# Splitting the expert weights beside the last feed-forward tiles, straight into place, instead of during the scan by way of HBM

## What was changed

The expert pieces are no longer split in chunks 1 to 3 and nothing of them is stored. Instead they are fetched as f32 once the first two chunks' rows of `R` are stored, into eight stages that lie in those rows. In each of the twelve end steps 0 to 11 four pieces are split, straight into their places in `WR`: ACT copies each high part, POOL subtracts the even low parts and DVE the odd ones. The first piece waits for the scan's end, piece 30 and on for the last projections' buffers. DVE's and POOL's subtractions stand ahead of the routing in each step. The inputs of the feed-forward tiles move on POOL too: three come together in step 3 and six in step 4.

```diff
@@ -54,6 +54,9 @@
 GT = 4
 PIECES = E * 6
 SHARED = 8
+NSTAGE, PER_STEP = 8, 4
+ORDER = [e * 6 + k for e in (3, 4, 5, 6, 7, 0, 1, 2) for k in range(6)]
+LATE = 30
 NH = 3
 PW = 2 * FF
 NBUF = 8
@@ -103,7 +106,6 @@
         xs = nc.dram_tensor("xs", [NT * P, D], F32, kind="Internal").ap()
         xr = nc.dram_tensor("xr", [NT * P, D], F32, kind="Internal").ap()
         crows = nc.dram_tensor("crows", [NC * B * NS, CH], F32, kind="Internal").ap()
-        wsp = nc.dram_tensor("wsp", [P, PIECES * PW], BF16, kind="Internal").ap()
 
 
         R = sb("R", [P, NT, D])
@@ -197,7 +199,6 @@
         hs = carve(NH, CH)
         g = carve(2, CH)
         raw = carve(2, FF)
-        cut = [yb[:, :, :].rearrange("p a d -> p (a d)").bitcast(BF16), carve(FF).bitcast(BF16)]
         assert at[0] <= E * EW
         z = sg[:, :, :].rearrange("p u (b d) -> p u b d", b=B)
         zT = av[:, :, :].rearrange("p u (b k r) -> p u b k r", b=B, k=KD)
...
@@ -246,6 +247,9 @@
         def batch(u):
             return u % U // TPC
 
+        def flat2(ap):
+            return ap.rearrange("p t d -> p (t d)")
+
         def Rt(c, u):
             return flat(R[:, bass.ds(tok(c, u), 1), :])
 
@@ -272,11 +276,7 @@
 
         def piece(c, j):
 
-            if c == 0:
-                return j // 3 if j % 3 == 2 else None
-            if j % 3 != 2:
-                return SHARED + (c - 1) * 2 * U + j // 3 * 2 + j % 3
-            return None
+            return j // 3 if c == 0 and j % 3 == 2 else None
 
         def raw_of(n):
 
@@ -284,24 +284,36 @@
             if n < KD * 2:
                 k, half = divmod(n, 2)
                 return dst, (sgW, suW)[half][k * P:(k + 1) * P, :]
-            if n < SHARED:
-                k = (n - KD * 2) // B
-                return dst.rearrange("p (k n) -> p k n", k=2), sdW[k * 2 * P:(k + 1) * 2 * P, :].rearrange("(k p) n -> p k n", p=P)
-            e, k = divmod(n - SHARED, 6)
+            k = (n - KD * 2) // B
+            return dst.rearrange("p (k n) -> p k n", k=2), sdW[k * 2 * P:(k + 1) * 2 * P, :].rearrange("(k p) n -> p k n", p=P)
+
+        def parts_of(n):
+
+            if n < KD * 2:
+                return wgu(WSh, *divmod(n, 2)), wgu(WSl, *divmod(n, 2))
+            k, b = divmod(n - KD * 2, B)
+            lo = KD * 2 * FF + (b * KF + 2 * k) * D
+            return WSh[:, lo:lo + FF], WSl[:, lo:lo + FF]
+
+        def stage_of(i):
+
+            b, q = divmod(i % NSTAGE, NSTAGE // B)
+            return flat2(R[:, b * NU + 2 * q:b * NU + 2 * q + 2, :])
+
+        def expert_raw(i):
+            e, k = divmod(ORDER[i], 6)
+            dst = stage_of(i)
             if k < 4:
                 return dst, guW[e, (k // 2) * P:(k // 2 + 1) * P, (k % 2) * FF:(k % 2 + 1) * FF]
             return dst.rearrange("p (k n) -> p k n", k=2), \
                 dnW[e, (k - 4) * 2 * P:(k - 3) * 2 * P, :].rearrange("(k p) n -> p k n", p=P)
 
-        def parts_of(n):
-
-            if n < KD * 2:
-                return wgu(WSh, *divmod(n, 2)), wgu(WSl, *divmod(n, 2))
-            if n < SHARED:
-                k, b = divmod(n - KD * 2, B)
-                lo = KD * 2 * FF + (b * KF + 2 * k) * D
-                return WSh[:, lo:lo + FF], WSl[:, lo:lo + FF]
-            return cut[n % 2][:, 0:FF], cut[n % 2][:, FF:PW]
+        def expert_parts(i):
+            w = ORDER[i] * PW
+            return WRb[:, w:w + FF], WRb[:, w + FF:w + PW]
+
+        def pieces_of(s):
+            return range(max(s * PER_STEP, 0), min((s + 1) * PER_STEP, PIECES))
 
         def unit_of(j, after):
 
@@ -471,9 +483,7 @@
                 if (k := piece(c, j)) is not None:
                     sp.wait_ge(S["whi"], k + 1)
                     sp.wait_ge(S["wlo"], k + 1)
-                    if (w := k - SHARED) >= 0:
-                        sp.dma_start(wsp[:, w * PW:(w + 1) * PW], cut[k % 2]).then_inc(S[f"wst{k % 2}"], 16)
-                    if k + 2 < SHARED + PIECES:
+                    if k + 2 < SHARED:
                         fetch(k + 2)
                 if c >= 2 and j in (21, 22):
                     rows_r(c - 2, j - 21)
@@ -489,23 +499,20 @@
             for c in range(NC):
                 walk(slot, c, None)
 
-            sp.wait_ge(S["st"], NC * NTILE)
-            sp.wait_ge(S["y"], NC * NTILE)
-            for b in range(2):
-                sp.wait_ge(S[f"wst{b}"], 16 * (PIECES // 2))
-
-            def whole(e):
-                sp.dma_start(WRb[:, e * 6 * PW:(e + 1) * 6 * PW], wsp[:, e * 6 * PW:(e + 1) * 6 * PW]).then_inc(S["wrl"], 16)
-
-            for e in range(3, E):
-                whole(e)
-            sp.wait_ge(S["o"], NT)
-            sp.wait_ge(S["ye"], 2 * NC)
-            for e in range(3):
-                whole(e)
-            for f in range(NC - 2, NC):
-                for b in range(B):
-                    rows_h(f, b)
+            def fetch_expert(i):
+                if i >= NSTAGE:
+                    sp.wait_ge(S["ehi"], i - NSTAGE + 1)
+                    sp.wait_ge(S["elo"], (i - NSTAGE) // 2 + 1)
+                    sp.wait_ge(S["eld"], (i - NSTAGE + 1) // 2)
+                dst, src = expert_raw(i)
+                sp.dma_start(dst, src).then_inc(S[f"re{i % NSTAGE}"], 16)
+
+            sp.wait_ge(S["xr"], 16 * B * 2)
+            stores = {32: (NC - 2, 0), 36: (NC - 2, 1), 40: (NC - 1, 0), 44: (NC - 1, 1)}
+            for i in range(PIECES):
+                fetch_expert(i)
+                if i in stores:
+                    rows_h(*stores[i])
             for f in range(NC - 2, NC):
                 for b in range(B):
                     rows_r(f, b)
@@ -598,12 +605,23 @@
             walk(slot, 1, 2)
             walk(slot, 2, 3)
             walk(slot, NC - 1, None)
-            for s in range(-1, ENDS - 1):
+            for s in range(PIECES // PER_STEP):
                 if s == 3:
                     gp.wait_ge(S["rv3"], NC)
                     nc.gpsimd.tensor_tensor(rs[:, 0, :], rs[:, 0, :], expo[:, 0:U], ALU.pow).then_inc(S["sq3"], 1)
-                if (q := FIRST_END + s + 1) < NT and q - FIRST_END >= 1:
-                    ffn_input(q // U, q % U)
+                if s < 3:
+                    ffn_input(NC - 2, U - 4 + s)
+                if s == 3:
+                    for q in range(Q3 - 1, Q3 + 2):
+                        ffn_input(q // U, q % U)
+                if s == 4:
+                    for u in range(2, U):
+                        ffn_input(NC - 1, u)
+                for i in pieces_of(s):
+                    if i % 2 == 0:
+                        gp.wait_ge(S["ehi"], i + 1)
+                        hi, lo = expert_parts(i)
+                        nc.gpsimd.tensor_tensor(lo, stage_of(i), hi, ALU.subtract).then_inc(S["elo"], 1)
 
 
             def gather_h(t):
@@ -859,8 +877,6 @@
                     act.wait_ge(S[f"rin{k % 2}"], 16 * (k // 2 + 1))
                     if KD * 2 <= k < SHARED:
                         act.wait_ge(S["gat"], k - KD * 2 + 1)
-                    if k >= SHARED + 2:
-                        act.wait_ge(S[f"wst{k % 2}"], 16 * ((k - SHARED) // 2))
                     nc.scalar.activation(parts_of(k)[0], raw[:, k % 2, :], ACT.Copy).then_inc(S["whi"], 1)
                 if c >= 2 and 19 <= j < 19 + U // 2:
                     scaled(c - 2, 2 * (j - 19))
@@ -941,6 +957,15 @@
                 if s in (6, 7, 8, 9):
                     for u in range(TPC):
                         scaled(NC - 2 + (s - 6) // 2, (s - 6) % 2 * TPC + u)
+                for i in pieces_of(s):
+                    if i == 0:
+                        act.wait_ge(S["st"], NC * NTILE)
+                        act.wait_ge(S["y"], NC * NTILE)
+                    if i == LATE:
+                        act.wait_ge(S["o"], NT)
+                        act.wait_ge(S["ye"], 2 * NC)
+                    act.wait_ge(S[f"re{i % NSTAGE}"], 16 * (i // NSTAGE + 1))
+                    nc.scalar.activation(expert_parts(i)[0], stage_of(i), ACT.Copy).then_inc(S["ehi"], 1)
 
             def step5(s):
                 if s < RT:
@@ -1428,6 +1453,11 @@
                     logits8(u + 1)
                     if u + 2 == U:
                         score_max(NC - 1)
+                for i in pieces_of(s):
+                    if i % 2:
+                        v.wait_ge(S["ehi"], i + 1)
+                        hi, lo = expert_parts(i)
+                        V.tensor_tensor(lo, stage_of(i), hi, ALU.subtract).then_inc(S["eld"], 1)
                 routing(s)
 
             def step5(s):
@@ -1867,6 +1897,9 @@
                         pe.wait_ge(S["a5"], s - 2)
                     else:
                         pe.wait_ge(S["a"], NT - 2 + s)
+                    if s == 1:
+                        pe.wait_ge(S["elo"], PIECES // 2)
+                        pe.wait_ge(S["eld"], PIECES // 2)
                     for half in range(2):
                         last = product(PS[:, bank5(s - 1) + half, :], KD, hT[:, p],
```

(2 more changed lines are left out.)

## The computation

```python
h = _layernorm(x) * (1 + ca) + sa
x = x + ga * ssm_block(h)            # in_proj, conv, silu, scan over 16 states, out_proj, residual
h = _layernorm(x) * (1 + cb) + sb
# feed-forward: E = 8 experts, H = 256, I = 512, TOP_K = 1
logits = x @ router_w.T
top_vals, top_idx = jax.lax.top_k(logits, TOP_K)
scores = sigmoid(scatter(top_vals))
xr = x[None, :, :] * scores.T[:, :, None]
gate, up = jnp.split(jnp.einsum('eth,ehf->etf', xr, gate_up_proj), 2, axis=-1)
routed = jnp.einsum('etf,efh->eth', up * silu(gate), down_proj).sum(axis=0)
shared = silu(x @ shared_gate_w) * (x @ shared_up_w) @ shared_down_w
x = x + gb * (shared + routed)
```

## Baseline

| | |
|---|---|
| time, median of 3 | 776.63 us (776.24 to 776.76) |
| the profiled execution | 779.57 us, its span 777.7 us |
| PE matmul | 609.7 us busy (78%) |
| DVE | 559.8 us (72%) |
| POOL | 425.7 us (55%) |
| ACT | 336.6 us (43%) |
| HBM | 70.58 MB read, 26.35 MB written |

### One profiled run, no edit

One profiled execution on the slowest core, in us unless ns is written; L12 is line 12 of the kernel. 1 busy time (PEld: TensorE's weight loads), 2 busy tenths in 40 slices (PEclk: granted clock), 3 DMA queues, 4 the chain that ended last, 5 costly groups with the idle time before them and its releaser, 6 DMA issues.

```text
span 777.7 us, 11064 instructions
## 1 busy us (share of the span) xinstructions
PE 609.7 (78%) x3187; PEld 358.0 (46%) x3232; DVE 559.8 (72%) x1130; ACT 336.6 (43%) x704; POOL 425.7 (55%) x431
## 2 busy tenths in 40 slices
PE   2577047787688668898678987989969999999994
PEld 1452034433233224454344544556545666666662
DVE  4647569898877767787899988765883666566664
ACT  0224345668743546445745455335413333333330
POOL 1103718664599645887567667534007766666622
PEclk9599557999888689999989999999988999999998
DMA  6801102323346634365347655892304323222310
GB/s 170 238 0 30 56 2 80 99 68 105 112 145 199 199 96 135 103 182 153 123 155 254 185 153 176 305 428 80 136 29 133 97 79 85 81 79 89 85 37 15
DMA packets 58157, 96.76 MB, mean 124 GB/s; under 512 B 11976, under 2 KB 29651, under 8 KB 56980
## 3 DMA queue, kind: packets, MB, share of 16 engines
q1 hardware_dynamic: 49540, 81.32, 32.4%
q0 software_dynamic: 5616, 14.43, 6.4%
q10 hardware_dynamic: 2944, 0.30, 0.3%
HBM read 70.58 MB, written 26.35 MB: 125 GB/s over the span
## 4 chain that ended last, share of the span: by engine, by line
PE 43%; DVE 16%; ACT 8%; issue 8%; POOL 4%; DMA 1%; DVEq 0%; POOLq 0%; ACTq 0%
PE PS L1618 9%; PE PS L1619 9%; PE PS L1617 8%; DVE WR L1179 5%; PE PS L1568 4%; PE PS L1624 3%; DVE PS L1172 3%; POOL WR L566 2%; PE PS L1511 1%; PE PS L1521 1%; PE PS L1559 1%; PE PS L1611 1%; ACT WR L796 1%; DVE av L1234 1%; DMA out<-yb,idout 1%
## 5 line engine op out<-in xcount | busy, mean ns | idle before, releaser
L566 POOL TENSOR_TENSOR WR<-WR 128x512 f32<-128x512 f32 x96 | 124.1, 1295 | 79.5 <-DVE WR L1179 74.3
L1179 DVE TENSOR_TENSOR_SCAN WR<-WR,PS 128x512 f32<-128x512 f32 x96 | 122.9, 1280 | 15.4 <-issue 6.7
L1568 PE MATMUL PS<-WR,CST 128*128 128x512 f32 x192 | 110.9, 662 | 3.2 <-POOL WR L566 3.0
L796 ACT ACTIVATE WR<-H,WR 128x512 f32<-128x512 f32 x96 | 68.8, 718 | 49.2 <-DVE WR L1179 49.0
L1559 PE MATMUL PS<-WR 96*128 96x512 bf16 x96 | 40.6, 425 | 50.9 <-DVE WR L1179 49.2
L1441 DVE TENSOR_TENSOR av<-sg,PS 128x512 f32<-128x512 f32 x39 | 26.8, 688 | 65.4 <-ACT sg L951 65.4
L612 POOL DMA_INDIRECT H<-xs,idin x39 | 39.6, 1015 | 58.9 <-DVEq L1350 47.4
L629 POOL DMA_INDIRECT out<-yb,idout x39 | 39.3, 1009 | 52.1 <-DVE yb L1455 38.9
L1172 DVE TENSOR_TENSOR PS<-H,PS 128x512 f32<-128x512 f32 x96 | 65.8, 686 | 0.0
L951 ACT ACTIVATE sg<-PS 128x512 f32<-128x512 f32 x39 | 23.3, 597 | 86.4 <-PE PS L1619 86.4
L1618 PE MATMUL PS<-WR,hT 128*128 x156 | 59.6, 382 | 1.2 <-issue 0.2
(11 more groups left out here) (248 smaller groups left out, 1567.2 us busy)
## 6 DMA issues: line engine op xcount, KB each, us to landing
WR<-crows SPq DMA_DIRECT2D x64, 192.0 KB, 3.3
WR<-wsp SPq DMA_DIRECT2D x8, 1536.0 KB, 13.8
WR<-crows SPq DMA_DIRECT2D x64, 128.0 KB, 3.2
WR<-in_L_ffn_gate_up_proj SPq DMA_DIRECT2D x32, 256.0 KB, 3.2
wsp<-yb SPq DMA_DIRECT2D x24, 256.0 KB, 2.1
wsp<-WR SPq DMA_DIRECT2D x24, 256.0 KB, 2.1
WR<-crows SPq DMA_DIRECT2D x64, 64.0 KB, 3.3
WR<-in_L_ffn_down_proj SPq DMA_DIRECT2D x16, 256.0 KB, 3.1
```

What stands on the lines that cost most here:

```text
L566: nc.gpsimd.tensor_tensor(g[:, k % 2, :], hs[:, k % NH, :], cs[:, k % NCS, :], ALU.mult).then_inc(S["g"], 1)
L796: nc.scalar.activation(dA[:, k % 2, :], dl(c, X), ACT.Exp, scale=Apar[:, i:i + 1]) \
L1179: V.tensor_tensor_scan(hs[:, k % NH, :], dA[:, k % 2, :], PS[:, i % 2, :], state[:, i:i + 1], ALU.mult, ALU.add).then_inc(S["sc"], 1)
L1568: T.matmul(PS[:, 3, :], ident, g[:, (c * NTILE + i) % 2, :], start=(i in (0, NA)), stop=(i in (NA - 1, NTILE - 1))).then_inc(S["y"], 1)
```

## Timing with the edit

Change in run time: +2.6%.

| | before | after |
|---|---|---|
| time, median of 4 | 776.58 us (776.24 to 776.76) | 797.07 us (795.69 to 801.09) |
| ratio, 95% interval | | 1.0264 (1.0223 to 1.0305) |
| span of the profiled execution | 777.7 us | 799.3 us (its time, 801.09 us, is the highest of the four) |
| ACT busy | 336.6 us | 337.6 us |
| DVE busy | 559.8 us | 586.7 us |

The change is slower by 2.6%, 20.5 us, although it moves 25 MB less. The chain of waits shows where the scan ends: the last sum of a state's outputs (DVE, a product with `WR` and `PS`) stands in the kernel before and in the one after as follows (start, length, engine and line).

A forecast was written before the change was run, and what follows sets the result against it. DVE scans were taken to pace the scan stretch, PE the early end steps and DVE with the routing the later ones. 776.6 - 6 (scan) + 10.5 (end stretch) = 781 us, 8 times in 10 within 772 to 789.

The forecast's parts named there:

- the end stretch: Last scan to routing ids: added splitting work, waits for copies and stalls lengthen it by about 10.5 us.
- DVE's subtractions: Last feed-forward tiles: 0.69 us each, two a step; eight in the routing add 5.5 us, waits for copies 2 more.
- The scan stretch: About 207 to 490 us: copies and subtractions leave it, about 8 us on the chain of waits; -6 us booked.
- the discount: Scan: a neighbour takes over part of each removed operation, so 6 us are booked of about 8 on the chain.
- PE bounds the early steps, so half of this hides: Last feed-forward tiles: of 30 us added on ACT and 17 us on DVE, half hides because PE bounds the early steps.
- late reloads: Steps 4 to 6: POOL's feed-forward inputs delay its low parts, stages reload late, ACT stalls before the next tanh: 3 us.
- The big reload gives nothing back: The big reload ended long before its first use, so it gives no time back.

## Review

### Why the time came out higher than forecast

The forecast was 781 us within 772 to 789: 6 us won in the scan, 10.5 us lost in the end stretch, between the end of the last scan and the row ids that start the gathers. It was 797.07 us. The sign of both terms was right, and both sizes were wrong; the second by a factor of three (89.7 us before, 120.6 us after, 30.9 us more).

**The main cause.** The splitting of the expert weights was taken from a stretch where it cost some 10 us and put into one where it costs 30.6 us. That it is the splitting and nothing else is shown by a kernel in which as many bytes are loaded straight to the experts' places and no engine works on them: it took 768.35 us, ratio 0.987, and its end steps have the lengths of the kernel before to 0.02 us (but for 1.3 us between the last product and the ids, at a granted clock of 0.75 instead of 1.00). Put back part by part, by ratios to the kernel before times 776.6 us, and by the length of the end stretch in each trace:

| | us | added | end stretch, us | added |
|---|---|---|---|---|
| no engine works on the pieces | 766.5 | (10.1 below the kernel before) | 91.0 | (1.3 above the kernel before) |
| ACT's 48 copies put back | 775.0 | +8.5 | 97.5 | +6.5 |
| and DVE's 24 subtractions | 787.3 | +12.3 | 108.2 | +10.8 |
| and POOL's 24 subtractions (the change) | 797.1 | +9.8 | 120.6 | +12.4 |

The intervals of these ratios are 0.2 to 0.4% to either side, so a term of the first kind is known to some 3 to 5 us; the two kinds agree within that. Each part was put back on top of the ones above it, and another order could divide the sum otherwise. The next table says where in the end stretch each part was paid (the end steps are the feed-forward's last tiles, one to a step; the routing stands in steps 8 to 13, and steps 0 to 11 have the pieces):

| added, us | steps 0 to 7 | steps 8 to 11 | from there to the ids |
|---|---|---|---|
| ACT's copies | 6.2 | 1.6 | -1.3 |
| DVE's subtractions | 1.8 | 7.8 | 1.2 |
| POOL's subtractions | 6.7 | 5.2 | 0.4 |
| the forecast booked, in all | 3 | 7.5 | 0 |
| measured, in all | 14.8 | 14.5 | 1.7 |

The three parts of a column make up its measured row to 0.1 us, but for the last one, which also has the 1.3 us of the kernel without the work. That last piece follows the granted clock: 4.8 us at 1.00 before and with the copies alone, 6.0 to 6.5 us at 0.74 to 0.76 in the other three.

**The scan stretch: counted right, then cut down.** The forecast counted the copies and subtractions that lay on the chain of waits, 8 us, and booked 6, because a neighbour would take over part of each. Up to 290 us its pieces have subtractions such as the first of these two, behind that only copies such as the second (start, length, engine and line):

```profile
228.34 1.08 POOL WR L595
...
304.72 0.52 ACT yb L864
```

The last scan ended 8.9 us sooner in the trace of the change. In that of the kernel without the work it ended 11.5 us sooner, but two executions of the same scan code ended it at 482.11 and 479.93 us, so some 2 us of this are one execution against another. By the time of the 49th of the 96 scans (301.5 us before, 295.3 us after) 6.2 us had been won, where the chain has 5.3 us of this work; in the rest 2.8 us, where it has 2.7 us. So the chain's count came back whole, and the discount made up 2 of the 2.9 us by which the booking fell short. This error worked against the larger one: the scan gave more than was booked.

**"PE bounds the early steps, so half of this hides": the step that failed.** The forecast compared busy shares (52 of 60 us on PE, 45 on DVE, 23 on ACT) and put added work into the gaps; its sum then held no term for the copies' own 30 us; they came in only as waits of DVE in the routing steps and as stalls behind late reloads. In the end steps the engines follow one another: tanh on ACT, two products on DVE, transposes on PE, copy on ACT, subtraction on DVE. Added work stands in front of the next link wherever the engine's order puts it. ACT's copies cost 8.5 us by the ratio and 6.5 us in the end stretch, 6.2 us of it in steps 0 to 7, though ACT had been busy only 33.8 of its 89.7 us: they made the tanh late in the steps where ACT also scales or normalizes rows (step 7 went from 5.90 to 7.97 us with copies alone) and cost nothing in steps 8, 10 and 11.

**DVE's subtractions: nearly right.** The forecast took 0.69 us for each, booked the eight in the routing steps (5.5 us) with 2 us of waiting for copies, and let the sixteen in the early steps hide. With POOL's half left out 19 of the 24 took 0.68 or 0.69 us; they added 16.0 us to DVE's busy time in the end stretch (81.5 against 65.5 us) and cost 7.8 us in steps 8 to 11, and only 1.8 us in steps 0 to 7. With them behind the routing in each step, so that the routing needn't wait for ACT's copies, the ratio fell from 1.0264 to 1.0213, about 4 us, with intervals that overlap, and the end stretch by 3.7 us, with DVE as busy as before. Waiting is thus the smaller part.

**POOL's subtractions: the term that was missing.** The forecast charged them only through late reloads of the stages, 3 us. Spreading POOL's inputs so that the stages come free sooner gave 0.9 us by the ratio (797.68 us, ratio 1.0252 against 1.0264) and 2.3 us in the end stretch, so that term is real and about as small as booked. In all POOL's subtractions cost 9.8 us by the ratio and 12.4 us in the end stretch, and what they take is mostly DVE's time. While POOL subtracts, a DVE instruction that reads two operands from SBUF waits for it: a pair of subtractions takes 2.80 us instead of 1.29 us, the routing's eight scans 2.91 instead of 1.03 us. Over the end stretch DVE was busy 12.3 us longer for the same 186 instructions (93.8 against 81.5 us in the kernel without POOL's half). With all 48 low parts on DVE and none on POOL the kernel took 797.22 us, ratio 1.0242: the share given to POOL saved nothing. The Trainium skill, "SBUF — State Buffer", section "Who interferes with whom", describes this as an exclusive lock on a port pair that DVE and GpSimd share: a DVE instruction with two SBUF inputs contends for it with a GpSimd instruction that reads SBUF, and one with at most one SBUF input does not, outside the 2-port modes. The traces agree: 2.80 against 1.29 us for the former, 0.68 us in both kernels for the products that read one operand from PSUM. The page names the mechanism that the forecast lacked.

**"The big reload gives nothing back": right.** A kernel with loads and no work on the pieces has the end steps unchanged.

What stays open is the share of the clock. The granted clock over the end stretch was 0.98 without work on the pieces, 0.95 with the copies, 0.92 with DVE's half too and 0.87 in the changed kernel, and PE's busy time there rose from 77.4 to 88.3 us. By an estimate from these two figures slower matmuls after PE's new pauses are at most some 11 of the 30.6 us; they weren't separated and are contained in the terms above.

### What to carry to other kernels

Before moving work to engines with gaps, write down the order in which the engines wait for one another there, and charge the added work in full wherever it stands ahead of a link; an engine at 40% busy can be full in that sense. Before splitting elementwise work between DVE and POOL, look at where both inputs lie: two subtractions from SBUF on each took 2.80 us, four on DVE alone 2.5 us, while DVE's products that read PSUM kept their length beside POOL. So half of such work on POOL may pay beside DVE work that reads PSUM; that was not tried. Before discounting what the chain of waits names of the work to be removed, have a reason: 8 us stood there, 6 were booked, and 8.9 us came back.

### What the runs showed of the hardware

- Both engines' instructions stretch when they meet, by no more than the other's instruction is long: POOL's subtraction of 128x512 took 1.15 to 1.61 us in the changed kernel, DVE's 0.68 to 1.64 us.
- Small instructions suffer most for their length. In the kernel with DVE's subtractions behind the routing of each step, the timeline has a pair of POOL's subtractions, and beside them DVE's operations on 128x32 integers:

```profile
572.63 2.27 POOL L624 TENSOR_TENSOR WR<-R,WR 128x512 bf16<-128x512 f32 x2 [7.01 <-ACT WR L968]
```

```profile
573.85 1.08 DVE L1344 TENSOR_SCALAR ptile<-posi 128x32 int32<-128x32 int32 x1
574.97 0.18 DVE L1345 TENSOR_SCALAR posi<-posi 128x32 int32<-128x32 int32 x1
```

The two are alike in size and operands, and the one beside POOL, whose pair ends at 574.90 us, took six times as long. It reads a single tensor, so having one input doesn't by itself keep an instruction out of POOL's way.
- A pause of PE costs beyond its length. In the changed kernel PE had no matmul for 3.59 us from 506.9 us on. The granted clock was 1.00 from 500 to 508.5 us and 0.50 from 509 to 515.5 us (the 1.2 GHz level of the two), so it also held for the first matmuls behind the pause: five of 128x512 took 0.63 us each instead of 0.38 us.
